# A message-passing kernel on one core: the edge stage compares, weights and counts in one instruction per tile

**Profile.** How to read it: one execution, slowest core, us unless ns; L and a number is a source line. 1 busy time by engine, 2 the same in 40 slices (tenths; PEclk the granted TensorE clock), 3 DMA queues, 4 the chain that set the end, 5 groups by cost and what they waited for, 6 DMA issues and landing times. The chain is left out here.

```text
span 1675.1 us, 29301 instructions
## 1 busy us (share of the span) xinstructions
PE 1307.0 (78%) x8524; PEld 1149.1 (69%) x8524; DVE 1034.6 (62%) x4934; ACT 815.2 (49%) x1880; POOL 1352.0 (81%) x1189
## 2 busy tenths in 40 slices
PE   6999999999977768677777777677777187877773
PEld 5888888888866657666766666566666166666662
DVE  5888888888864554454455444554545067777776
ACT  3666666666643334333333333333333027777775
POOL 7777878787888888888888787888887488999985
PEclk9999999999997988888788887988888689999997
DMA  9993444445444444444444454444445668888854
GB/s 372 381 354 104 79 76 79 77 83 88 77 67 78 66 63 75 71 63 63 78 64 64 64 79 62 67 78 63 65 64 114 193 258 314 330 319 326 323 217 157
DMA packets 114764, 235.21 MB, mean 140 GB/s; under 512 B 17264, under 2 KB 77232, under 8 KB 111024
## 3 DMA queue, kind: packets, MB, share of 16 engines
q0 software_dynamic: 75264, 64.68, 28.8%
q1 hardware_dynamic: 28080, 137.15, 21.2%
q10 hardware_dynamic: 11264, 31.52, 5.8%
HBM read 135.88 MB, written 97.40 MB: 139 GB/s over the span
## 5 line engine op out<-in xcount | busy, mean ns | idle before, releaser
L304 POOL DMA_INDIRECT acc<-shared,row_sb x392 | 636.6, 1624 | 145.9 <-issue 98.4
L742 DVE TENSOR_TENSOR shared<-shared 128x192 f32<-128x192 f32 x196 | 70.4, 359 | 488.8 <-ACT shared L607 488.6
L506 PE MATMUL XTZ<-constants_sb,x_shared 128*128 128x128 f32 x588 | 120.1, 318 | 226.8 <-DMA x_shared<-x_odd,src_sb 226.6
L291 POOL DMA_INDIRECT x_shared<-xa,src_sb x196 | 214.5, 1094 | 60.2 <-issue 45.1
L291 POOL DMA_INDIRECT x_shared<-x_odd,src_sb x196 | 207.4, 1058 | 59.7 <-issue 45.4
L506 PEld LDWEIGHTS XTZ<-constants_sb,x_shared 128*128 128x128 f32 x588 | 67.3, 153 | 257.1 <-DMA x_shared<-x_odd,src_sb 244.6
L466 PE MATMUL OC<-constants_sb,shared 128*128 128x193 f32 x784 | 233.5, 385 | 0.0
L615 ACT COPY shared<-XTZ 128x384 f32<-128x384 f32 x196 | 93.7, 478 | 285.3 <-PE XTZ L506 285.1
L449 PE MATMUL OC<-shared 128*128 128x161 f32 x784 | 201.0, 342 | 2.5 <-ACT shared L579 2.1
L453 PE MATMUL OC<-shared 128*128 128x161 f32 x782 | 192.3, 331 | 0.0
L579 ACT ACTIVATE shared<-OC,is_last 128x161 f32<-128x161 f32 x392 | 155.0, 395 | 75.6 <-PE OC L453 41.4
(11 more groups left out here) (92 smaller groups left out, 2855.2 us busy)
## 6 DMA issues: line engine op xcount, KB each, us to landing
acc<-xnt_zeros SPq DMA_DIRECT2D x50, 644.0 KB
out<-shared SPq DMA_DIRECT2D x98, 320.0 KB, 9.0
x_shared<-xa SPq DMA_DIRECT2D x13, 2254.0 KB, 8.9
shared<-acc SPq DMA_DIRECT2D x13, 2254.0 KB, 15.4
dstrow_sb<-dst_rows ACTq DMA_DIRECT2D x49, 576.0 KB, 4.2
acc<-shared,row_sb POOLq DMA_INDIRECT x392
x_shared<-x_last SPq DMA_DIRECT2D x13, 448.0 KB, 9.4
x_shared<-xa,src_sb POOLq DMA_INDIRECT x196, 2.9
```

The lines of the kernel that those rows point to most:

```text
L291: pool.indirect_dma_start(out=x_sb[:, slot, j * ROWA:(j + 1) * ROWA], out_offset=None, in_=(xa, x_odd)[j], in_offset=bass.IndirectOffsetOn ...
L304: pool.indirect_dma_start(out=acc, out_offset=bass.IndirectOffsetOnAxis(ap=row_sb[:, t:t + 1], axis=0), in_=comb_sb[:, k % RING, j, :], in ...
L506: last = nc.tensor.transpose(XT[:, b * P:(b + 1) * P], x_sb[:, a % X_RING, column:column + P], ident_sb[:, :])
```

**Old kernel.**

- median of 3 runs: 1676.55 us (1674.86 to 1677.23)
- time of the profiled execution: 1676.98 us
- its span, first to last instruction: 1675.1 us
- busy share of the span: PE, DVE, ACT, POOL: 78%, 62%, 49%, 81%
- edge stage: 0 to 1327.4 us
- node stage: 1330 to 1675 us

**Computes.**

```python
f = fctp(x, lin1);  gs, gv = f_s[src], f_v[src]            # features of the source node
weight = silu(edge_attr_8 @ fc_w1 / sqrt(8)) @ fc_w2 / 8    # 192 weights for each edge
edge_feat = concat(gs*ys*w1, sum(gv*yv)*w4/sqrt(3), gs*yv*w2, gv*ys*w3)
mid  = segment_sum(edge_feat, dst, 50000) / sqrt(16)
conv = fctp(mid, lin2);  angle = 0.1 * (mid_s @ lin3_w) / sqrt(96) * node_vec1
x = layernorm(x + cos(angle) * fctp(x, sc) + sin(angle) * conv)
```

**Modification.** The comparison and the count become one instruction for each tile. `scalar_tensor_tensor` compares the row of destinations with the edge's own, multiplies by the weights and sums into `later_cnt`. So `same_sb` now holds weights, not ones: an upper triangle with its diagonal in its first half, 2^-8 in its second. The product in `combine` now gives, for edge e, the sum over edges up to e, which is the whole sum at the last edge, the only one that is kept. To make the carried part come out with 2^-8, `lin2` is scaled by 2^-8 and `is_last` is 2^8 in place of 1. The count now includes the edge itself, so its bounds move from 0 and 1 to 1 and 2. `is_last` becomes a two-input instruction that multiplies by a constant tile `back`, which a memset on GpSimd fills. `TAIL` goes from 8 to 10.

```diff
-TAIL = 8
+TAIL = 10
+HANDED = 2.0 ** -8
@@ tiles: back [P, 2] is new, junk_sb goes; the semaphore cnt_done goes
@@ gpsimd
+            pool.memset(back[:, :], 1.0 / HANDED).then_inc(prep, 1)
@@ scalar and vector
-            act.wait_ge(prep, 2)
+            act.wait_ge(prep, 3)
@@ vector
-                         (lin2_a_sb, s96), (lin2_b_sb, s96)):
+                         (lin2_a_sb, s96 * HANDED), (lin2_b_sb, s96 * HANDED)):
-            dve.wait_ge(prep, 2)
+            dve.wait_ge(prep, 3)
                     for j in range(2):
                         r = d % CHUNK * 2 + j
-                        last = nc.vector.tensor_scalar(same_sb[:, d % SLOTS, j, :].rearrange("p (b e) -> p b e", b=2),
-                                                       dstrow_sb[:, chunk % ROUNDS, r:r + 2, :],
-                                                       dst_f[:, 2 * d + j:2 * d + j + 1], None, ALU.is_equal)
+                        last = nc.vector.scalar_tensor_tensor(
+                            same_sb[:, d % SLOTS, j, :], dstrow_sb[:, chunk % ROUNDS, r:r + 2, :].rearrange("p b e -> p (b e)"),
+                            dst_f[:, 2 * d + j:2 * d + j + 1], weight_sb[:, :], ALU.is_equal, ALU.mult,
+                            accum_out=later_cnt[:, d % 2, j:j + 1])
                     last.then_inc(same_done, 1)
@@ after the add of line 715
-                    dve.wait_ge(same_done, d + 1)
-                    for j in range(2):
-                        last = nc.vector.tensor_tensor_reduce(
-                            out=junk_sb[:, j, :], in0=same_sb[:, d % SLOTS, j, :], in1=weight_sb[:, :], scale=1.0,
-                            scalar=0.0, op0=ALU.mult, op1=ALU.add, accum_out=later_cnt[:, d % 2, j:j + 1])
-                    last.then_inc(cnt_done, 1)
@@ after line 726
-                    dve.wait_ge(cnt_done, d + 1)
-                    nc.vector.scalar_tensor_tensor(shift_sb[:, d % 2, :], later_cnt[:, d % 2, :], 0.0,
+                    dve.wait_ge(same_done, d + 1)
+                    nc.vector.scalar_tensor_tensor(shift_sb[:, d % 2, :], later_cnt[:, d % 2, :], 1.0,
                                                    to_spare[:, 2 * d:2 * d + 2], ALU.is_gt, ALU.mult
                                                    ).then_inc(spare_done, 1)
-                    nc.vector.tensor_scalar(is_last[:, 2 * d:2 * d + 2], later_cnt[:, d % 2, :], 1.0, None,
-                                            ALU.is_lt).then_inc(last_done, 1)
+                    nc.vector.scalar_tensor_tensor(is_last[:, 2 * d:2 * d + 2], later_cnt[:, d % 2, :], 2.0,
+                                                   back[:, :], ALU.is_lt, ALU.mult).then_inc(last_done, 1)
@@ constants
-        "weight": np.where(np.arange(2 * P)[None, :] < P, (np.arange(2 * P)[None, :] > order[:, None]) * 1.0,
-                           1.0 / (2 * P)).astype(f32),
+        "weight": np.concatenate([np.triu(np.ones((P, P))), np.full((P, P), HANDED)], axis=1).astype(f32),
```

More of the change, by code:

```diff
@@ L98, in gnn_program @@
         half_pi = sb("half_pi", [P, 1])
+        back = sb("back", [P, 2])
         dst_f = sb("dst_f", [P, NT])
@@ L134, in gnn_program @@
         same_sb = edge(SLOTS * 2 * 2 * P).rearrange("p (s j e) -> p s j e", s=SLOTS, j=2)
-        junk_sb = edge(2 * 2 * P).rearrange("p (j e) -> p j e", j=2)
         later_cnt = edge(2 * 2).rearrange("p (s j) -> p s j", s=2)
@@ L191, in gnn_program @@
         q_done, prod_done, feat_done = sem("q_done"), sem("prod_done"), sem("feat_done")
-        same_done, row_done = sem("same_done"), sem("row_done")
-        tm_done, ts_done, vq_done, cnt_done, spare_done = (sem(n) for n in ("tm_done", "ts_done", "vq_done", "cnt_done", "spare_done"))
+        row_done = sem("row_done")
+        tm_done, ts_done, vq_done, same_done, spare_done = (sem(n) for n in ("tm_done", "ts_done", "vq_done", "same_done", "spare_done"))
         last_done = sem("last_done")
```

**Outcome.** The kernel now needs 1.3% less time.

The changed kernel takes 1654.79 us (median of 4 runs, 1653.28 to 1658.26), 0.9874 of the kernel before (95% interval 0.9856 to 0.9891), 22 us less. On another chip, run again, it took 0.9846 (0.9822 to 0.987), 26 us less. The forecast was 1644 us, 33 less: the sign and the place were right, and a third of the gain did not arrive (a fifth on the second chip).

The account below looks back on a forecast made before the run. The prediction took GpSimd's 784 indirect DMAs to bound the edge stage. From 1676.98 us, -34.3 for stalls and +0.9 for `TAIL` gave 1643.6, stated as 1644 us, with an 8-in-10 range of 1631 to 1680.

Parts of the forecast that it names:

- The bound: Edge stage: as long as GpSimd's 784 indirect DMAs are; taking work from VectorE is by itself worth 0 us.
- The stalls: GpSimd's indirect DMAs: 51 long stalls (34.6 us) go, short ones (18.6 us) stay; net -34.3 us, bounds 0 and -53.2.
- The step that names the chain from the second comparison to the first count: VectorE: DMAs starting around the second comparison are let in only behind the first count, 0.54 to 0.80 us over floor.
- the hint beside it: VectorE's chain from 699 to 732: the comparison was its last one-input instruction; without it each long stall goes, -34.6 us.
- The waits for landed scatters: GpSimd from 450 to 1283 us: 7.7 us left outside its DMAs and gaps, about what these waits come to.
- A sign that the prediction named: End of GpSimd's gathers: if right, the last gather is at some 1241 us, 1282 less 34 less 7.5.
- `TAIL`: GpSimd's last scatters: four more stand alone, 2.10 us each in place of 1.87; +0.9 us, bounds -7.5 and +1.
- The new instruction's cost: VectorE: 418 ns as line 720, at most 0.50 us with the sum's reading; 140 us less work, worth 0 us.
- `feat_done`, the memset, the wait for `prep`, `is_last` in two-input form: Off GpSimd's path or covered by other waits, `feat_done` 0.13 us later (0.3 at most): each costs 0 us.
- The first: Rival: long stalls move to other places in VectorE's new chain, 50 us against 53; 1675 us, chance 0.17.
- the third: Rival: GpSimd also loses in front of line 699, 22 us more than with moved stalls; 1697 us, chance 0.12.
- The second: Rival: all of GpSimd's stalls go, by the skill's inference, -53.2 us; 1625 us, chance 0.05.

Follow-up runs that it names:

- the comparison with a sum: Kernel before, its comparison in two-input form and also writing a row sum that nobody uses, separate count kept: 1651.0 us, 0.9838 of the kernel before.
- the second profile: The changed kernel, unaltered, run again on another chip: 1650.04 us, 0.9846 of the kernel before.
- the four-deep pair: Changed kernel and kernel before, each scatter waiting for the one four before it, not two: 1626.73 us (0.9684) and 1657.79 us (0.9881).
- the four kernels with long stalls and two semaphores: Kernel before (1), and it with `TAIL` 10 (1.0008), with two-input comparison without a sum (1.0109), with built-in count (0.9995).
- the six without: Changed (0.9874, 0.9846), with `TAIL` 8 (0.9811, 0.9844), with third comparison without a sum (0.9873); kernel before, two-input comparison with a sum (0.9838).
- rows twice: Changed kernel, each load of destination rows issued a second time to a tile nobody reads: 1690.82 us, 1.0079 of the kernel before.
- the built-in count: Kernel before, its separate count as built-in scalar_tensor_tensor in place of custom tensor_tensor_reduce: 1675.4 us, 0.9995 of the kernel before.
- the comparison in two-input form: Kernel before, its comparison as compare times a tile of ones, no sum, separate count kept: 1697.05 us, 1.0109 of the kernel before.

**Why the prediction was partly right.**

**The bound: right.** The edge stage was GpSimd's indirect DMAs from end to end. VectorE lost 109 us of work and its wait in front of the products grew from 488.6 to 558.5 us. Even more work for it, in the comparison with a sum, came with a faster kernel.

**The stalls: right in size, half right in their cause.** Forecast -34.3 us, measured -32.7 (53.1 to 20.4), -35.8 in the second profile. The 51 long ones are gone and the short ones went from 18.6 to 20.4 us, forecast 18.9. The step that names the chain from the second comparison to the first count as what keeps GpSimd out, and which the change breaks, stands. What does not stand is the hint beside it, that the comparison matters as the last one-input instruction: in two-input form it stalls GpSimd more (63 long stalls). I also counted the reading of the sum as no more than 78 ns of VectorE's time; it is one of the two things that let GpSimd in; its direct rival, where the semaphore is raised, is untested.

**The waits for landed scatters: the step that failed.** The prediction found 7.7 us of GpSimd's time outside its DMAs from 450 to 1283 us, put it down to waits for landings, and then left it as it was, since the net of the stalls was taken off the time whole. In the kernel after, waits ahead of the last gather are 22.0 us where 12.4 were: +9.6, the term that is missing from the sum, for 1676.98 - 32.4 + 10.5 = 1655.1. The mechanism, as I read it: when a scatter lands 6.2 us after its start, and the commands in between last 5 us, each stall among them is hidden by that wait, and taking it out gives nothing. That the gain went into waits for landings is shown by the four-deep pair, in which the whole 32 us arrive; that a wait had hidden a stall is argued, not followed wait by wait. How much is mechanism and how much chance is less sure: the four kernels with long stalls and two semaphores have waits of 10.3 to 17.5 us, mean 13.3; the six without (rows twice left out) 13.4 to 22.0, mean 17.9. The two ranges overlap. The means put the systematic part at 4.6 us (an estimate from ten profiles); the rest of the 9.6 is no more than one kernel's profiles differ by. A sign that the prediction named shows it too: the last gather was to start at some 1241 us and starts at 1252.3.

**`TAIL`: right.** Forecast +0.9 us, with bounds. The idle time behind the last gather went up by 0.8 us (14.2 to 15.0), too little to time, and the last data were ready long before, as argued.

**The new instruction's cost: mis-sized, without effect.** Taken as 418 ns, at most 0.50 us with the reading; it is 478 + 80 ns, over that bound. The same instruction with float inputs and a constant (the built-in count) takes 419 ns, and the comparison in two-input form takes 478 ns without a sum too, so the 60 ns more come with the integer input or the edge's own number beside a second tensor, and not with the sum. VectorE saved 109 us in place of 140.

**`feat_done`, the memset, the wait for `prep`, `is_last` in two-input form: right at nothing.** TensorE is busy for all of 165 to 450 us, as before.

**The rivals.** The first (long stalls move) and the third (GpSimd loses ahead of the chain too) expected at least 50 us of stalls; there are 20.4, and no DMA that starts within 0.2 us ahead of line 701 is stalled. The second, in which a two-input instruction cannot hold up descriptor writing, expected none; but nearly every short stall left ends with a two-input instruction, up to 0.30 us in the new comparison, and this chain has no one-input instruction between line 701 and the products any more. So for these DMAs the trace speaks against the inference in the Trainium skill from which that rival came (SBUF — State Buffer, "Who interferes with whom"), and for the rule beside it, that two-input instructions contend. An indirect DMA also takes its row numbers from SBUF, though, and no run here tells whether it is held up at that reading, which the rule covers, or at writing its descriptors, which the inference is about.

**What to carry to other kernels.**

Where GpSimd issues indirect DMAs back to back, look at the spread of their durations and not at their mean, and lay each long one beside VectorE's timeline: here 51 of 784 held two thirds of what a rearrangement could give, and VectorE's busy time said nothing about it. Before counting such a gain as whole, look for waits in the same stream that the stall was hiding; here giving the scatters more semaphores and spare rows than two was worth 28 us on top of the change (1654.8 to 1626.7), as much as the change itself had brought (22 to 26) or more, and with it the change brings its whole 32.

**What the runs showed of the hardware.**

- Comparison, add and count back to back on VectorE held up the indirect DMAs that started in the comparison for 0.54 to 0.93 us, through two instruction boundaries; with a sum read out behind the comparison, 0.30 us at most. That an additional instruction made the kernel 45 us faster was not expected.
- An indirect scatter of one tile lands about 4.2 us after its start when only scatters are in flight (the steady pace of two scatters behind the last gather). Beside gathers and loads the 28 late ones of the changed kernel landed 5.2 to 7.1 us after their start, the one of 516.95 above, beside a 576 KB load, at 6.2.
- Up to eight scatters in flight did not slow GpSimd's issuing of them (1.597 us mean against 1.593).
